# A decoder layer with its first step, last pairs and last product rearranged

## What was changed

In the first step VectorE splits the last weights before it waits for the sums of the third head, and takes the reciprocal of the fourth head behind the first copy of turned probabilities. In the last batch the last three pairs are turned into three banks in rotation (the turned bank and the two that held q and k), the last two pairs turn both heads in one go, the turn of the last context (TL) moves from step 7 to step 6, and the rounding of the feed-forward weights moves from step 3 to behind the last step. Ten and four matmuls without use are put around the spread of the first maximum. In the last product each of the four chunks has its own bank, for the product and for the turn back, and all turns stand behind all products.

```diff
@@ -59,7 +59,7 @@
 AFTER_LAST = ["UX", "OX"]
 
 LAST_PLACE = {k: t for k, t in PLACE.items() if t not in [*PREPARE, *AFTER_LAST]}
-LAST_PLACE[7, 0] = "TL"
+LAST_PLACE[6, 1] = "TL"
 LAST_PLACE |= {(PAIRS_PER_BATCH, n): t for n, t in enumerate(AFTER_LAST)}
 PLACES = {"first": {k: t for k, t in PLACE.items() if t in [*PREPARE, *OWN]}, "mid": PLACE, "last": LAST_PLACE}
 
@@ -244,8 +244,8 @@
 
         wq_bank = q_banks[0][:].bitcast(F16)
         h_banks = [*score_bank, *pT_bank]
-        yT_banks = [q_banks[0], o_bank]
-        y_banks = [side_bank, score_bank[0]]
+        yT_banks = [q_banks[0], o_bank, *pT_bank]
+        y_banks = [side_bank, *score_bank, acc_bank]
 
 
         load_x = [sem("load_x_even"), sem("load_x_odd")]
@@ -372,6 +372,19 @@
         def side_at(kind, j, place):
             return PLACES[kind].get((j, place))
 
+        def late(kind, j):
+
+            return kind == "last" and j >= PAIRS - 3
+
+        def turned_in(kind, j, r):
+            if late(kind, j):
+                return (turned_bank, *q_banks)[(2 * (j - PAIRS + 3) + r) % 3]
+            return turned_bank
+
+        def copied_before(kind, g, j, r):
+
+            return 2 * g + r - (2 if late(kind, j) and (j > PAIRS - 3 or r) else 0)
+
         block = ctx.enter_context(nc.Block())
 
 
@@ -453,11 +466,11 @@
                             if t == QT - 1 and n == 2:
                                 last.then_inc(score_raw, 1)
 
-            def turn_probs(slot):
+            def turn_probs(slot, bank):
 
                 for kt in range(QT):
                     for t in range(QT):
-                        last = nc.tensor.transpose(turned_bank[:, kt * S + t * P:kt * S + (t + 1) * P],
+                        last = nc.tensor.transpose(bank[:, kt * S + t * P:kt * S + (t + 1) * P],
                                                    prob[:, slot, t, kt * P:(kt + 1) * P], ident[:])
                 last.then_inc(pT_raw, 1)
 
@@ -552,8 +565,13 @@
                     pe.wait_ge(exp_done, 2 if kind == "first" and j == 0 else 2 * g + 4)
                     scores(j % 2)
                 pe.wait_ge(prob_done, 2 * g + 1)
-                wait(pe, pT_done, 2 * g)
-                turn_probs(2 * j % 8)
+                wait(pe, pT_done, copied_before(kind, g, j, 0))
+                turn_probs(2 * j % 8, turned_in(kind, j, 0))
+                no_scores = kind == "last" and j >= PAIRS - 2
+                if no_scores:
+                    pe.wait_ge(prob_done, 2 * g + 2)
+                    pe.wait_ge(pT_done, copied_before(kind, g, j, 1))
+                    turn_probs(2 * j % 8 + 1, turned_in(kind, j, 1))
 
                 if not (kind == "first" and j < 1):
                     wait(pe, o_done, g - 1)
@@ -568,11 +586,14 @@
                 if not (kind == "first" and j < 1):
                     if j == 1:
                         pe.wait_ge(side_free, side_index(kind, b, "W1"))
+                    if late(kind, j):
+                        pe.wait_ge(pT_done, 2 * g)
                     slot = 2 * (j - 1) % 4
                     values((j - 1) % PAIRS, (slot, slot + 1), 1 - parity if j == 0 else parity)
-                pe.wait_ge(prob_done, 2 * g + 2)
-                pe.wait_ge(pT_done, 2 * g + 1)
-                turn_probs(2 * j % 8 + 1)
+                if not no_scores:
+                    pe.wait_ge(prob_done, 2 * g + 2)
+                    pe.wait_ge(pT_done, copied_before(kind, g, j, 1))
+                    turn_probs(2 * j % 8 + 1, turned_in(kind, j, 1))
 
 
 
@@ -666,9 +687,11 @@
 
             pe.wait_ge(xn3_done, LAST)
             turn_rows(pT_bank[1], NT - 4, QT)
+            keep_warm(10, ident[:], ident[:], side_bank[:, 0:P])
             spread_max(0, acc_bank[:, P:2 * P])
             pe.wait_ge(xn3_done, B)
             turn_rows(pT_bank[0], NT - 2, QT)
+            keep_warm(4, ident[:], ident[:], side_bank[:, 0:P])
             pe.wait_ge(ffn_wT_done, 2)
 
             for n in range(CHUNKS):
@@ -690,24 +713,22 @@
 
             def turn_back(n):
                 pe.wait_ge(yT_done, n + 1)
-                wait(pe, y_done, n - 1)
                 for k in range(4):
-                    last = nc.tensor.transpose(y_banks[n % 2][:, k * P:(k + 1) * P],
+                    last = nc.tensor.transpose(y_banks[n][:, k * P:(k + 1) * P],
                                                xrT[:, (4 * n + k) * P:(4 * n + k + 1) * P], ident[:])
                 last.then_inc(y_raw, 1)
 
             tiles_of = {True: 0, False: 0}
             for n in range(CHUNKS):
-                wait(pe, yT_done, n - 1)
                 for c in range(FT):
                     tiles_of[by_act(n, c)] += 1
                     pe.wait_ge(hq_act if by_act(n, c) else hq_dve, tiles_of[by_act(n, c)])
-                    last = nc.tensor.matmul(yT_banks[n % 2][:], w2_qT[:, c, :], h_q[:, c, n * 512:(n + 1) * 512],
+                    last = nc.tensor.matmul(yT_banks[n][:], w2_qT[:, c, :], h_q[:, c, n * 512:(n + 1) * 512],
                                             start=(c == 0), stop=(c == FT - 1))
                 last.then_inc(yT_raw, 1)
-                if n >= 1:
-                    turn_back(n - 1)
-            turn_back(CHUNKS - 1)
+
+            for n in range(CHUNKS):
+                turn_back(n)
 
 
         @block.scalar
@@ -885,7 +906,7 @@
             act.wait_ge(b2_done, 1)
             for n in range(CHUNKS):
                 act.wait_ge(yT_raw, n + 1)
-                nc.scalar.activation(xrT[:, n * 512:(n + 1) * 512], yT_banks[n % 2][:], ACT.Identity,
+                nc.scalar.activation(xrT[:, n * 512:(n + 1) * 512], yT_banks[n][:], ACT.Identity,
                                      bias=b2_scaled[:], scale=s2_col[:]).then_inc(yT_done, 1)
 
 
@@ -907,8 +928,8 @@
             def invert_sums(slot):
                 nc.vector.reciprocal(rinv[:, slot], rowsum[:, slot]).then_inc(rinv_done, 1)
 
-            def keep_turned(slot):
-                nc.vector.tensor_copy(pT[:, slot].rearrange("p k q -> p (k q)"), turned_bank[:]).then_inc(pT_done, 1)
+            def keep_turned(slot, bank):
+                nc.vector.tensor_copy(pT[:, slot].rearrange("p k q -> p (k q)"), bank[:]).then_inc(pT_done, 1)
 
             def statistics(k, src, n):
 
@@ -1009,31 +1030,29 @@
                 nc.vector.tensor_reduce(max3[:, bass.ds(b - 1, 1)], rows.rearrange("p t d -> p (t d)"), X_AXIS, ALU.max
                                         ).then_inc(max3_done, 1)
 
-            def weights(j):
...
+            def weight_scales():
+                dve.wait_ge(load_ffn, 16 * 4)
...
+            def round_weights():
+                dve.wait_ge(w_t_done, 1)
+                nc.vector.tensor_scalar(w1_q[:].rearrange("p c d -> p (c d)"), w_t[:, 0:F], ROUND, None, ALU.subtract
+                                        ).then_inc(w_q_done, 1)
+                nc.vector.tensor_scalar(w2_q[:], w_t[:, F:2 * F].rearrange("p (f c) -> p c f", c=FT), ROUND, None,
+                                        ALU.subtract).then_inc(w_q_done, 1)
 
             def step(kind, b, parity, i, j):
                 g = b * PAIRS + j
                 prepare, cross = kind != "last", kind != "first"
                 more_scores = ahead(kind, j, 2)
-                if ahead(kind, j, 1):
+                if ahead(kind, j, 1) and not (kind == "first" and j == 0):
                     dve.wait_ge(exp_done, 2 * g + 4)
                     invert_sums((2 * j + 3) % 8)
                 if kind == "mid" and j == PAIRS - 1:
@@ -1054,7 +1073,15 @@
                     dve.wait_ge(score_raw, 2 * g + 5)
                     maxima(0, (2 * j + 4) % 8)
                 dve.wait_ge(pT_raw, 2 * g + 1)
-                keep_turned(2 * j % 4)
+                keep_turned(2 * j % 4, turned_in(kind, j, 0))
+                if kind == "first" and j == 0:
+
+                    dve.wait_ge(exp_done, 4)
+                    invert_sums(3)
+                no_scores = kind == "last" and j >= PAIRS - 2
+                if no_scores:
+                    dve.wait_ge(pT_raw, 2 * g + 2)
+                    keep_turned(2 * j % 4 + 1, turned_in(kind, j, 1))
                 if more_scores:
                     dve.wait_ge(score_raw, 2 * g + 6)
                     maxima(1, (2 * j + 5) % 8)
@@ -1075,14 +1102,15 @@
                 if more_scores:
                     dve.wait_ge(exp_done, 2 * g + 5)
                     invert_sums((2 * j + 4) % 8)
-                dve.wait_ge(pT_raw, 2 * g + 2)
-                keep_turned(2 * j % 4 + 1)
+                if not no_scores:
+                    dve.wait_ge(pT_raw, 2 * g + 2)
+                    keep_turned(2 * j % 4 + 1, turned_in(kind, j, 1))
                 if kind == "mid" and j == PAIRS - 2:
                     statistics(2, x2_of(b), b)
                 if kind == "mid" and j == PAIRS - 1:
                     cross_norm(b)
-                if kind == "last":
-                    weights(j)
+                if kind == "last" and j == 0:
```

(17 more changed lines are left out.)

## The program it belongs to

```python
x = x + attn(layernorm(x))             # rmsnorm, then q, k, v, softmax(q k^T / 8) v, w_out
x = x + xattn(ctx, ctx, layernorm(x))  # one head of width 128, 512 keys
x = x + ffn(layernorm(x))

def quant_linear(x, w, b):
    xq, s_in = quant_act_uint8(x)              # s_in = max(x) / 255 over the whole tensor
    wq, s_w = quant_weight_int8_perchannel(w)  # s_w = max(abs(w)) / 127 for each output channel
    bq = quant_bias_int32(b, s_in, s_w)
    return xq @ wq.T + bq
ffn = quant_linear(relu(quant_linear(x, w1, b1)), w2, b2)
```

## The kernel as it stood

| | |
|---|---|
| median of 3 runs | 403.11 us (402.93 to 403.12) |
| profiled execution, its own time | 403.67 us |
| profiled execution, its span | 401.7 us |
| mean granted TensorE clock | 0.987 |
| TensorE busy | 379.6 us (94%) |
| VectorE busy | 325.9 us (81%) |
| ScalarE busy | 259.6 us (65%) |
| GpSimd busy | 164.0 us (41%) |
| chain that ended last | PE 64%, DVE 20%, issue 10%, ACT 4% |

### Profiler output for the unedited kernel

One profiled execution on the slowest core, in us unless ns is written; L12 is line 12 of the kernel. 1 busy time (PEld: TensorE's weight loads), 2 busy tenths in 40 slices (PEclk: granted clock), 3 DMA queues, 4 the chain that ended last, 5 costly groups with the idle time before them and its releaser, 6 DMA issues.

```text
span 401.7 us, 9053 instructions
## 1 busy us (share of the span) xinstructions
PE 379.6 (94%) x2983; PEld 286.1 (71%) x2983; DVE 325.9 (81%) x777; ACT 259.6 (65%) x807; POOL 164.0 (41%) x179
## 2 busy tenths in 40 slices
PE   8899999999999999999999999999999999988675
PEld 7678777787777777777778777777777767656222
DVE  4869778869897789869895989778986998557895
ACT  4967676756768556767675666756676776515574
POOL 3645534534544345434454444434542444401000
PEclk9989999999999999999999999999999999999699
DMA  7500000001000100001000100010000000000003
GB/s 234 147 15 2 2 2 0 2 3 39 2 3 0 41 0 0 0 0 39 0 0 0 39 0 0 0 39 0 0 0 0 28 1 2 0 2 0 0 2 104
DMA packets 12310, 7.50 MB, mean 19 GB/s; under 512 B 1280, under 2 KB 11264, under 8 KB 12288
## 3 DMA queue, kind: packets, MB, share of 16 engines
q1 hardware_dynamic: 11856, 6.69, 5.6%
q10 hardware_dynamic: 432, 0.52, 0.5%
HBM read 6.16 MB, written 1.05 MB: 18 GB/s over the span
## 4 chain that ended last, share of the span: by engine, by line
PE 64%; DVE 20%; issue 10%; ACT 4%; DVEq 1%; POOL 1%; POOLq 0%; ACTq 0%
PE turned_bank L460 13%; PE o_bank L469 12%; PE score L450 11%; PE acc_bank L476 5%; DVE pT L911 4%; DVE negmax L904 4%; PE side_bank L433 3%; PE q_bank L433 3%; PE side_bank L527 3%; PE q_bank L435 3%; PE q_bank L434 3%; DVE h_max L1220 2%; PE side_bank L434 2%; PE side_bank L435 2%; PE side_bank L523 2%
## 5 line engine op out<-in xcount | busy, mean ns | idle before, releaser
L1264 POOL TENSOR_TENSOR prob<-prob,rinv 128x512 f32<-128x512 f32 x128 | 132.6, 1043 | 149.5 <-DVE rinv L908 149.4
L725 ACT ACTIVATE prob<-score,negmax 128x256 f32<-128x256 f32 x252 | 117.3, 473 | 71.8 <-DVE negmax L904 70.1
L904 DVE TENSOR_REDUCE negmax<-score 128x2 f32<-128x512 f32 x126 | 85.8, 682 | 28.1 <-PE score L450 26.8
L911 DVE COPY pT<-turned_bank 128x512 f32<-128x512 f32 x128 | 86.9, 679 | 11.5 <-PE turned_bank L460 11.1
L460 PE MATMUL turned_bank<-ident,prob 128*128 128x128 f32 x512 | 84.1, 287 | 3.9 <-DVE pT L911 3.4
L460 PEld LDWEIGHTS turned_bank<-ident,prob 128*128 128x128 f32 x512 | 53.9, 141 | 37.4 <-issue 26.0
L469 PE MATMUL o_bank<-pT,v_sb 128*64 128x256 f32 x512 | 69.4, 392 | 0.8 <-DVE pT L911 0.8
L725 ACT ACTIVATION_READ_ACCUMULATOR prob<-score,negmax 128x1 f32 x252 | 50.9, 202 | 0.0
L716 ACT ACTIVATE q_hi<-q_bank 128x512 fp32r<-128x512 f32 x63 | 38.0, 603 | 11.9 <-PE q_bank L435 11.0
L469 PEld LDWEIGHTS o_bank<-pT,v_sb 128*64 128x64 f32 x512 | 31.0, 136 | 19.9 <-issue 7.2
L896 DVE TENSOR_TENSOR q_lo<-q_bank,q_hi 128x512 fp32r<-128x512 f32 x63 | 42.7, 680 | 0.0
(11 more groups left out here) (229 smaller groups left out, 614.8 us busy)
## 6 DMA issues: line engine op xcount, KB each, us to landing
c_sb<-in_ctx_dram SPq DMA_DIRECT2D x8, 256.0 KB, 3.0
x_sb<-in_x_dram SPq DMA_DIRECT2D x8, 128.0 KB, 2.7
out_dram<-xn_all SPq DMA_DIRECT2D x4, 256.0 KB, 2.3
big<-in_L_attn_wk_dram ACTq DMA_DIRECT2D x2, 256.0 KB, 4.7
big<-in_L_attn_wq_dram SPq DMA_DIRECT2D x2, 256.0 KB, 5.7
big<-in_L_attn_wv_dram SPq DMA_DIRECT2D x2, 256.0 KB, 6.4
wo_sb<-in_L_attn_w_out_dram SPq DMA_DIRECT2D x1, 512.0 KB, 7.7
w_sb<-in_L_ffn_w_dram SPq DMA_DIRECT2D x2, 256.0 KB, 4.7
```

Of the source, the lines that this page charges most:

```text
L725: last = nc.scalar.activation(prob[:, slot, t, :], banks[r][:, t * S:(t + 1) * S], ACT.Exp, bias=negmax[:, slot, t:t + 1], scale=1.0, accu ...
L904: nc.vector.tensor_reduce(negmax[:, slot], banks[r][:].rearrange("p (t k) -> p t k", k=S), X_AXIS, ALU.max, negate=True).then_inc(max_done, 1)
L911: nc.vector.tensor_copy(pT[:, slot].rearrange("p k q -> p (k q)"), turned_bank[:]).then_inc(pT_done, 1)
L1264: nc.gpsimd.tensor_tensor(prob[:, slot], prob[:, slot], rinv[:, slot].unsqueeze(2).to_broadcast([P, QT, S]), ALU.mult).then_inc(prob_done, 1)
```

## Forecast, written ahead of the run

TensorE was taken to bound the long middle (94% busy), with gains at the two ends. Terms of 1.5, 0.8, 1.7, 0.4 and 1.6 us were summed to 6.0 us, giving 397.1 us, range 395.2 to 399.3.

## Measured

Change in run time: -1.2%.

| | before | after |
|---|---|---|
| median | 403.12 us (4 runs, 402.93 to 403.13) | 398.28 us (4 runs, 397.71 to 398.40) |
| ratio to before | | 0.9878 (95% interval 0.9861 to 0.9896) |
| profiled execution, its own time | 403.67 us | 397.71 us |
| profiled execution, its span | 401.7 us | 395.9 us |
| mean granted TensorE clock | 0.987 | 0.999 |

The change takes 4.8 us. The two profiled spans differ by 5.8 us: that of before is an execution in which the clock fell in the first step, which it does not in all, and that of after is the shortest of its four runs.

The account below looks back on a forecast made before the run.

Parts of the forecast that it names:

- The first step: Start of the kernel: splitting the last weights in VectorE's wait shortens TensorE's idleness and holds its clock, together 1.5 us.
- the hole in VectorE: VectorE's 0.74 us wait for the third exponentials' sums: with the split there, the next copy comes about 0.75 us sooner.
- the clock: TensorE's clock was expected to hold behind its second turn at the kernel's start, worth another 0.75 us.
- The lead is carried through the middle: The 1.5 us gained at the start is carried through the long middle, where TensorE is the limit.
- The rival, a worse phase in the loop: Loop: shifted start worsens VectorE and TensorE phase, 0.14 us lost in each of 48 steps, 403.8 us; chance of slower 0.03.
- The rounding of the weights: Last batch: moving VectorE's 0.75 and 1.09 us behind the last copies saves 0.8 us, as TensorE hides part.
- The last pairs: End of attention: three banks remove TensorE's 0.88 and 0.78 us waits for copies out of one turned bank, 1.7 us.
- The fillers: Before the spread of the maximum: if the clock holds, it and the first product behind it gain 0.4 us together.
- The last product: Kernel's end: own banks start the last addition some 1.8 us sooner; as stores then crowd, 1.6 us is counted.

## Afterwards

### Why the prediction was nearly right, and where it was not

The kernel takes 4.8 us less (403.12 to 398.28, ratio 0.9878); the forecast was 6.0 us less. The main cause of the gain is that waits were taken away at the two ends, ahead of and behind a long middle in which TensorE has no time to lose or to win back. By events of the two traces, the first step gave 2.2 us, the rounding of the weights 1.0, the last pairs 2.1, the fillers 0.5 and the last product 0.2. The traced execution of before is one in which the clock fell at both ends; over all runs the first step gave about 1.4 and the fillers 0.2 to 0.5.

- **The first step, forecast 1.5 us, 0.75 for the hole in VectorE and 0.75 for the clock.** Alone it took 1.5 us (401.68 for 403.23, ratio 0.9963, interval 0.9949 to 0.9978). The hole was right: 0.80 us. The clock was right in kind, and its size is not one number: of 41 executions of the kernel before, the 18 with a mean granted clock of 0.987 or less had a median of 404.00 us, the 23 with 0.990 or more 402.61 us. The trace that the forecast was read from is of the first group, in which the slow stretch costs 1.4 us; 18 in 41 of that is 0.6 us on average, and 0.80 and 0.6 make 1.4. So the 0.75 us forecast for the clock is near the average by luck: it is the average of runs with the fall and runs without, and the forecast took it to be the cost in each. The two profiles, one at either side of this, differ by 2.2 us in the first step, and this is most of why they differ by 5.8 us in all where the medians differ by 4.8.
- **The lead is carried through the middle.** Right. Between the first turn of the second step and the last batch the two traces run alike: a group of scores early in the last batch begins at 311.86 us before and 309.77 after, 2.09 us apart, as far as the first step had brought them. The rival, a worse phase in the loop at 0.14 us a step, showed in no trace.
- **The rounding of the weights, counted at 0.8 of its 1.84 us.** Alone it took 1.0 us by the ratio of the runs (0.9975, interval 0.9959 to 0.9990; medians 402.74 and 403.23) and 0.95 us by events. TensorE's wait of 0.7 us for the cross-attention's probabilities went with it. The rounding moved to where VectorE waits for the last residual. Its two instructions are also shorter there: about 0.42 and 0.61 us in the four traces that have them behind the last step, and 0.83 and 1.17 in the four that have them in step 3. In the traces of the kernel before and of the changed one GpSimd works beside them at the old place and stands at the new one; whether that is the reason was not tested.
- **The last pairs, forecast 1.7 us from waits of 0.88 and 0.78 us.** Alone they took 2.4 us (401.02 for 403.23, ratio 0.9940, interval 0.9915 to 0.9964); by events it is 2.07 us. The sum left out a third wait, 0.44 us between them, closed by turning two heads in one go and the last context in between. That the three waits, 2.10 us, match the 2.07 is luck: a new wait of 0.57 us for the result of the values took their place, and TensorE's own work in the stretch fell by about as much, from 7.99 to 7.46 us.
- **The fillers, forecast 0.4 us.** By events 0.51 us, of which 0.31 is the matmul of the maximum (0.80 to 0.49 us); with them TensorE's idle time ahead of it fell from 2.70 to 0.46 us and the clock stayed at its upper level. But this matmul is slow only in some executions: without fillers and behind the same 2.70 us, it took 0.79 or 0.80 us in three traces and 0.49 in two. Beside those two the stretch with fillers is only 0.22 us shorter (28.89 for 29.11). So they give 0.2 us, and 0.3 more where the clock would have fallen. They were not run alone. Most of the first product behind it did not gain though its matmuls ran at the upper level, for it goes at the pace of VectorE's sixteen maxima, 0.60 us each.
- **The last product, forecast 1.6 us: the step that failed.** The forecast was that own banks bring the last addition 1.8 us forward and that the end follows it, less 0.2 us for crowded stores. It gave 0.17 us by events, and with the old relay put back into the changed kernel the stretch behind the scale of the hidden rows lasts 12.62 us instead of 12.44. Two terms were wrong. The last addition comes 1.15 us sooner, not 1.8. And the crowding of the stores was priced at 0.2 us and is 1.0: the output is 1.05 MB, which the DMA engines move in about 3.7 us at some 280 GB/s, and with own banks all turns stand behind all products, so the first addition comes 0.82 us later (6.28 us behind the scale, 5.46 before). The end then follows the start of the stores by 3.7 us of transfers and their landing, and the last addition no longer sets it. With only the first chunk's turn moved forward the last addition stayed where it was (8.01 us behind the scale, 8.08 without) and the end came 0.37 us sooner by the trace. The medians of the three kernels with the rest of the change (398.28, 398.69 and 398.15 us) lie too near for their intervals to part them; here the traces carry the proof.

The parts measured alone, 1.5, 1.0 and 2.4 us, with 0.5 and 0.2 from the traces, add up to 5.6 us, at the edge of the interval of the whole (0.9861, or 5.6 us). Most of the excess over 4.8 us can lie in two rough sizes: the last pairs are 2.1 us by events, within the wide interval of their five runs, and the fillers 0.2 to 0.5. With these the parts make 5.0 to 5.3 us. What is left is of the size of the spread of single runs, 0.7 us for the changed kernel, and was not settled. Some of that spread arises ahead of every part of the change: in the eight profiled executions the first turn starts between 16.48 and 17.47 us, in the two extremes behind the same instructions.

### What to carry to other kernels

Where one engine fills the middle, the gains lie in the first step and behind the last: walk each wait there, and trust a wait that the trace names, for the middle hands it on whole. At the end of a kernel look at the stores as an engine with a rate: once they run without a gap, the first one's start sets the end, and bringing the last result forward at the first one's cost gave 0.2 us here of 1.15. Before a slow stretch of TensorE's clock is priced from one profile, look at the clock of the other runs: the first step's row and the fillers' row here both come from an execution in which it had fallen.

### What the runs showed of the hardware

The same idle time of TensorE, 1.76 and 1.77 us at the same place of the same program, was followed by the lower clock in one execution (four transposes in 1.09 us, clock 0.61 on average over 4 us) and by the upper in another (0.63 us, clock 1.00). In a third, also behind 1.76 us, the transposes took 0.63 us and the clock fell only behind them (0.50 from 21 to 23 us). Behind 2.70 us of idle time (2.69 in one) ahead of the spread of the maximum, the two matmuls of the spread took 0.79 or 0.80 us in three executions and 0.49 in two, in which the clock fell only behind it. The shorter idle times of the change, 0.87 or 0.88 us in the first step (four executions) and 0.46 or 0.47 us before the spread (three), were always followed by the upper level. The Trainium skill, "TensorE: Matmul & The Clock Gate", says in its part 1 on the HAM clock gate, of the rise at a kernel's start, that the number of slow matmuls varies from run to run of one kernel. The traces here show the like of a fall behind idle time in the midst of a kernel, and the two groups of runs, 404.00 and 402.61 us, agree with it.

An f32 matmul of 128 columns appears as two matmul records of 0.12 us, so a filler of thirteen ran for 3.07 us.
